# Splitting the bf16 copy of the first LayerNorm between ScalarE and VectorE, and moving its buffer so that the first FFN weights can load early

**Profiler page.** How to read it: one execution, slowest core, us unless ns; L and a number is a source line. 1 busy time by engine, 2 the same in 40 slices (tenths; PEclk the granted TensorE clock), 3 DMA queues, 4 the chain that set the end, 5 groups by cost and what they waited for, 6 DMA issues and landing times.

```text
span 2852.3 us, 27999 instructions; the slowest of 8 cores (2829.1 to 2852.3 us)
## 1 busy us (share of the span) xinstructions
PE 2416.7 (85%) x10080; PEld 907.8 (32%) x10080; DVE 546.7 (19%) x760; ACT 656.4 (23%) x1131; POOL 162.3 (6%) x304
## 2 busy tenths in 40 slices
PE   3878758888899997947999999999999997978793
PEld 1323211111212222323444444444444443433341
DVE  1111356554333222130000000000000000010002
ACT  1222224455555650052111111111111100000001
POOL 1211111100000000000000000000000000000000
PEclk9889957898999998968999999999999998989897
DMA  8964553320000002022222222222222144546453
GB/s 233 251 197 153 167 172 116 116 89 15 1 1 1 1 1 89 30 89 100 70 67 69 72 67 68 73 67 68 73 67 68 52 142 146 145 139 190 140 154 126
DMA packets 96461, 276.70 MB, mean 97 GB/s; under 512 B 11716, under 2 KB 11844, under 8 KB 91976
## 3 DMA queue, kind: packets, MB, share of 16 engines
q0 software_dynamic: 37968, 156.26, 17.9%
q1 hardware_dynamic: 58360, 118.65, 13.4%
HBM read 224.54 MB, written 50.33 MB: 96 GB/s over the span
## 4 chain that ended last, share of the span: by engine, by line
PE 76%; DMA 7%; ACT 6%; DVE 6%; issue 4%; POOL 0%; ACTq 0%; DVEq 0%; POOLq 0%; SPq 0%
PE pb L177 74%; DMA GA<-XBT 3%; PE pb L179 2%; DMA GA<-X1S 2%; ACT GA L426 2%; DVE pb L423 2%; ACT GA L663 1%; DMA W2P<-GA 1%; ACT GA L240 1%; DVE GA L244 1%; DMA GA<-W2P 1%; DVE GA L464 1%; ACT GA L551 1%; ACT GA L558 1%; DVE GA L723 0%
## 5 line engine op out<-in xcount | busy, mean ns | idle before, releaser
L177 PE MATMUL pb<-GA 128*128 128x512 bf16 x8576 | 2064.1, 389 | 222.5 <-ACT GA L426 51.1
L177 PEld LDWEIGHTS pb<-GA 128*128 128x128 bf16 x8576 | 795.9, 99 | 1347.4 <-issue 527.2
L426 ACT ACTIVATE GA<-pb 128x512 bf16<-128x512 f32 x576 | 340.8, 597 | 328.0 <-PE pb L177 225.4
L177 PE MATMUL pb<-GA,CB 128*1 128x512 bf16 (+1 forms) x704 | 273.1, 403 | 2.8 <-DVE GA L643 2.8
L663 ACT ACTIVATE GA<-pb 128x512 bf16<-128x512 f32 x128 | 69.6, 595 | 840.5 <-PE pb L177 840.5
L643 DVE TENSOR_TENSOR GA<-GA,pb 128x512 bf16<-128x512 f32 x128 | 82.3, 685 | 911.3 <-ACT GA L640 883.5
L179 PE MATMUL pb<-GA,CB 64*64 64x512 bf16 x512 | 104.8, 427 | 82.5 <-ACT GA L240 52.8
L177 PEld LDWEIGHTS pb<-GA,CB 128*1 128x1 bf16 (+1 forms) x704 | 58.0, 82 | 277.3 <-issue 262.4
L423 DVE TENSOR_TENSOR pb<-pb,GA 128x512 f32<-128x512 f32 x128 | 88.6, 698 | 290.5 <-PE pb L177 282.8
L244 DVE CAST GA<-pb 128x512 bf16<-128x512 f32 x128 | 82.6, 686 | 273.2 <-PE pb L179 271.9
L723 DVE TENSOR_TENSOR GA<-pb,GA 128x512 f32<-128x512 f32 x32 | 20.6, 686 | 496.8 <-PE pb L177 438.2
(11 more groups left out here) (47 smaller groups left out, 392.1 us busy)
## 6 DMA issues: line engine op xcount, KB each, us to landing
GA<-W2P SPq DMA_DIRECT2D x256, 256.0 KB, 2.7
GA<-W2T POOLq DMA_DIRECT2D x128, 256.0 KB, 4.9
W2P<-GA SPq DMA_DIRECT2D x128, 256.0 KB, 5.3
GA<-W1S POOLq DMA_DIRECT2D x64, 512.0 KB, 3.7
GA<-W3S POOLq DMA_DIRECT2D x64, 512.0 KB, 3.9
GA<-XBT POOLq DMA_DIRECT2D x8, 2048.0 KB, 14.9
GA<-WQS POOLq DMA_DIRECT2D x4, 2048.0 KB, 11.2
GA<-XOWN SPq DMA_DIRECT2D x1, 8192.0 KB, 34.9
```

Source lines behind the costliest of these rows:

```text
L177: return e.matmul(out, lhsT, rhs, start=start, stop=stop, skip_group_check=True)
L426: texp = em.op("s", lambda e, qp=qp, slot=slot: e.activation(pbuf[slot], qp[:], AF.Exp, scale=SC), waits=_mx(dep, pbuf_rd[slot]))
```

**Starting point.**

| what | us |
|---|---|
| timed runs of the kernel | 2857.74 and 3147.08 |
| the profiled execution's own time | 2853.81 |
| its span (slowest core; the cores span 2829.1 to 2852.3) | 2852.3 |
| TensorE / ScalarE / VectorE busy | 2416.7 / 656.4 / 546.7 |
| 1226 to 1304 (LayerNorm loop): TensorE / ScalarE / VectorE busy | 20.32 / 52.38 / 24.68 |
| 1324 to 2260 (FFN, first part): TensorE busy, granted clock | 891.07, 1.00 |
| 2260 to 2852 (FFN, second part): TensorE busy, granted clock | 484.87, 0.91 |

**Computes.**

```python
# x: (2, 4096, 2048) float32; 16 query heads, one shared K/V head, width 128
x = _layernorm(x + attn(x, Wq, bq, Wk, bk, Wv, bv, Wo, bo))   # mask: pos_s < pos_t
hidden = fwht(silu(x @ W1.T) * (x @ W3.T))                     # hidden width 8192
x = _layernorm(x + hidden @ W2.T)
```

**Patch.**

`x1tm` moves to a free part of GA (from `O_KSQ`, 120832, up to 129024, just below `O_B`). The bf16 copy is two instructions: columns 0 to 1023 on ScalarE, 1024 to 2047 on VectorE. The first two groups of transposes wait for the first half, the last two for the second. The first loads of W1 and W3, into both buffers of each, wait only for the last matmuls of the output projection.

```diff
-        x1tm = [vb(O_C + i * 4096, 2048) for i in range(2)]
+        x1tm = [vb(O_KSQ + i * 4096, 2048) for i in range(2)]
...
-            ct = em.op("s", lambda e, k=k: e.copy(x1tm[k % 2], S1[k % 2]),
-                       waits=_mx(nm, x1tm_rd[k % 2]))
-            s1_rd[k % 2] = _mx(sp, ct)
+            ct0 = em.op("s", lambda e, k=k: e.copy(
+                x1tm[k % 2][:, 0:1024], S1[k % 2][:, 0:1024]),
+                waits=_mx(nm, x1tm_rd[k % 2]))
+            ct1 = em.op("v", lambda e, k=k: e.tensor_copy(
+                x1tm[k % 2][:, 1024:2048], S1[k % 2][:, 1024:2048]),
+                waits=_mx(nm, x1tm_rd[k % 2]))
+            s1_rd[k % 2] = _mx(sp, ct0, ct1)
...
-                        waits=_mx(ct, x1ps_rd[bank], tCB) if ci == 0 else (),
+                        waits=_mx(ct0 if c4 < 2 else ct1,
+                                  x1ps_rd[bank], tCB) if ci == 0 else (),
...
-        w1_rd = [_mx(tX1T, x1tm_rd[0], x1tm_rd[1]), _mx(tX1T, x1tm_rd[0], x1tm_rd[1])]
-        w3_rd = [_mx(tX1T), _mx(tX1T)]
+        w1_rd = [_mx(wo_rd[0], wo_rd[1]), _mx(wo_rd[0], wo_rd[1])]
+        w3_rd = [_mx(wo_rd[0], wo_rd[1]), _mx(wo_rd[0], wo_rd[1])]
```

**After the run.** The edit hardly moved the run time (-0.48%).

Timed side by side on one chip, the kernel with the change took 2848.08 us (median of 11 runs), the kernel before 2860.31 us (10 runs); the ratio is 0.9952 with a 95% interval of 0.9941 to 0.9964, that is 10 to 17 us less.

A forecast was written before the change was run, and what follows sets the result against it. ScalarE was taken to bound the LayerNorm loop, TensorE the stages after it. Gains of 7.6 us (copy) and 4.7 us (loads), less about 0.5, some 12 us, led from about 2856 us to 2844 us, range 2834 to 2855.

The forecast's parts named there:

- ScalarE bounds the loop, and the copy lies in its chain: LayerNorm loop between output projection and FFN: ScalarE bounds it, 8.54 us a block, with the whole 1.91 us bf16 copy in the chain.
- Halving the copy saves 0.95 us a block, 7.6 in all: LayerNorm loop: halving ScalarE's bf16 copy takes about 0.95 us out of each of 8 blocks, 7.6 us.
- VectorE needs at most 1.37 us for its half, and its statistics then nearly tie with ScalarE: LayerNorm loop: VectorE's copy, statistics and aggregation take 4.1 us, ScalarE asks some 4.2 us after; 0 to 2 us off.
- The early loads give 4.7 us: Loop to FFN: weights load during the loop, so the first matmul follows the last PSUM copy by about 0.15 us.
- sharing the DMA engines with the stores: During the LayerNorm loop: the stores and four weight loads share the DMA engines with much to spare.
- Nothing later gives it back: After the handover to the FFN: the gain of some 12 us stays, since TensorE is the bound there.
- a lower clock in the second part of the FFN: FFN's second part: TensorE granted 0.88 instead of 0.91 over 592 us would cost up to 20 us, ending at 2864 us.

**Why the prediction was right.**

The kernel became 0.48% faster (ratio 0.9952, 0.9941 to 0.9964), 2848.08 us where 2844 us and some 12 us of gain had been forecast. The main cause: two stretches of the critical path between the output projection and the FFN became shorter. The LayerNorm loop went from 71.7 to 65.2 us on every core because ScalarE copies half as many columns to bf16 (1.05 instead of 1.90 us in each of 8 blocks), and the time from the loop's last PSUM copy to the FFN's first SiLU went from 16.0 to 11.5 us in the mean because the first W1 load no longer stands in it. Together 10.9 us.

The forecast added up 7.6 us for the copy, 4.7 us for the loads and took off 0.5 us for VectorE's statistics; the traces show 6.5 and 4.4 us, and nothing to take off. So the mechanism was right, and the total came out close partly by luck: the copy's share was 1.1 us too high, and the 0.5 us taken off without need made up for some of it.

- **ScalarE bounds the loop, and the copy lies in its chain.** Right. The block shortened by 0.85 us (8.54 to 7.69), which is what the copy shortened (1.90 to 1.05 us). With the split put in alone and the weight loads left late, the loop was 65.2 to 65.3 us too.
- **Halving the copy saves 0.95 us a block, 7.6 in all.** The size was off. Half the columns took 1.05 us and not 0.95: 1.90 us for 2048 columns and 1.05 for 1024 leave some 0.2 us that does not shrink with the columns. That makes 8 x 0.85 = 6.8 us, and one small VectorE operation of the third block started 0.35 us late, which leaves 6.5. It did so on all 8 cores, and again on all 8 with the split put in alone, but not with VectorE's half copied twice or three times; the profile does not show why.
- **VectorE needs at most 1.37 us for its half, and its statistics then nearly tie with ScalarE.** This term was mis-sized. The bound was taken from a copy of 512 columns out of PSUM at 686 ns; 1024 columns from SBUF to SBUF took 0.69 us. So there was no tie but 0.6 us of reserve: with VectorE's half copied twice a block took 7.89 us instead of 7.74, copied three times 8.63 us, and there ScalarE's next step, the logarithm of the variance, waited 0.84 us for the statistics. The order of events was as forecast; the 0 to 2 us taken off for it were not needed.
- **The early loads give 4.7 us.** Right for the wait itself: from the start of the last PSUM copy to the first FFN matmul it went from 5.48 to 0.74 us on the slowest cores, and from 5.5 to 0.8 us in the mean of the 8 cores, 4.7 less. With the loads moved early alone, the stretch from last copy to first SiLU shortened by 5.2 us in the mean and the loop stayed at 71.7 to 71.8 us, so sharing the DMA engines with the stores cost the loop nothing; in the full change the stretch shortened by 4.4. The differences from 4.7 are mainly TensorE's clock, which the sum had left out (below).
- **Nothing later gives it back.** Right: from the first SiLU to the last Hadamard copy it is 972.3 to 972.6 us in both kernels, and the rest 558 to 565 us in both. What could have made the kernel slower, a lower clock in the second part of the FFN, did not come about.

The 10.9 us of the traces lie within the 10 to 17 us of the times. Whether the 2.8 us up to the middle of that interval are scatter or gain is open. In times, neither part could be shown alone: the ratios were 1.0015 (0.9985 to 1.0045) for the split and 0.9994 (0.9949 to 1.0040) for the early loads, where the traces show 6.5 and 5.2 us. The first interval even leaves out the gain that 6.5 us would be (0.9977). What is said about the two parts rests on stage lengths in one trace of each kernel, which for the loop agree within 0.1 us on all 8 cores. In the one execution traced with the split alone, the slowest core had lost up to 40 us against its neighbours before the loop began, at a lower granted clock.

How TensorE's clock enters: in the loop, where TensorE is busy for some 17 of 65 us, it is granted 0.50, the lower of its two levels (1.2 GHz), and it is still there when the FFN begins. The windows view from just before the FFN's first matmul, first core 1 of the kernel before (first matmul about 1297), then core 7 of the kernel after (1298.4), then core 1 of the kernel after (1289.7); each row gives the window in us, its length, the busy us of TensorE's matmuls, its weight loads, VectorE, ScalarE and GpSimd with the number of instructions, and then the clock, the third figure from the end:

```profile
1297.00:1299.00 2.00, 2.00 (x6) 0.71 (x6) 0.00 (x0) 0.00 (x0) 0.63 (x2) 0.50 0.78 213
1299.00:1301.00 2.00, 2.00 (x6) 0.71 (x5) 0.00 (x0) 0.00 (x0) 0.00 (x0) 0.50 1.02 408
1301.00:1303.00 2.00, 2.00 (x9) 0.83 (x8) 0.00 (x0) 0.00 (x0) 0.00 (x0) 0.81 0.42 172
1303.00:1307.00 4.00, 4.00 (x20) 1.82 (x19) 0.00 (x0) 0.78 (x1) 0.03 (x1) 1.00 0.00 1
```

```profile
1298.30:1300.30 2.00, 1.93 (x5) 0.73 (x6) 0.00 (x0) 0.00 (x0) 0.00 (x0) 0.50 0.00 0
1300.30:1302.30 2.00, 2.00 (x7) 0.73 (x6) 0.00 (x0) 0.00 (x0) 0.00 (x0) 0.68 0.00 0
1302.30:1304.30 2.00, 2.00 (x11) 0.93 (x10) 0.00 (x0) 0.00 (x0) 0.00 (x0) 1.00 0.00 0
```

```profile
1289.70:1291.70 2.00, 2.00 (x5) 0.70 (x6) 0.00 (x0) 0.00 (x0) 0.00 (x0) 0.50 0.00 0
1291.70:1293.70 2.00, 2.00 (x6) 0.73 (x5) 0.00 (x0) 0.00 (x0) 0.00 (x0) 0.50 0.00 0
1293.70:1295.70 2.00, 2.00 (x6) 0.69 (x5) 0.00 (x0) 0.00 (x0) 0.00 (x0) 0.54 0.00 0
1295.70:1299.70 4.00, 4.00 (x21) 1.77 (x19) 0.00 (x0) 0.20 (x1) 0.00 (x0) 1.00 0.00 0
```

Both kernels start the FFN at half clock and do 5 to 7 matmuls in 2 us until the upper level (2.4 GHz) is granted, then 10 or 11. On core 7 of after that came within 4 us of the start, on core 1 about 6 us after it. From the last PSUM copy to the first SiLU these two take 10.6 and 11.8 us, so the moment of the rise moves the gain by about 1.2 us from core to core. Windows of 0.5 us on all 48 cores of the six traced kernels (before, after and four test variants) bear this out. From the last PSUM copy to the first SiLU a core takes the wait before the first matmul, 8.0 to 8.2 us of work, and half of the time that it spends at the lower level, which was 2.5 to 6.0 us. In the mean that time was 4.6 us before, 5.1 us with the change and 3.3 us with the loads early alone, and the wait was 5.5, 0.8 and 1.0 us. So in the full change the clock took about 0.3 us from the 4.7 us (4.4 are left), and with the loads early alone it gave 0.7 us on top of 4.5 (5.2 in all). Why the rise comes sooner on one core than on another is open.

**What to carry to other kernels.**

When one engine runs a serial chain between two matmul stages, add up its instructions per block and move the part that another engine can do in its idle time; then check what that engine does next, for its own work must still be ready when it is asked for (here 0.6 us were left). Look for buffers whose place alone makes a load wait: moving 8 KB per partition let four loads be issued some 60 us before their use, which was worth two thirds of what the split gave. For gains under half a per cent compare the lengths of the stages on all cores, not spans or a few times.

**What the runs showed of the hardware that was not expected.**

- A float32 to bf16 copy on VectorE from SBUF to SBUF took 0.69 us for 1024 columns; out of PSUM the same time went into 512 columns (686 ns). The Trainium skill, "VectorE: DVE Perf Modes", section "Mode 2×_2P — use both read ports for one tensor", says that a copy within SBUF can read one tensor through both ports, also with float32, and that PSUM has one read port for VectorE. The trace agrees: twice the columns in the same time, though here the copy also changes the type to bf16.
- On ScalarE the same kind of copy took 1.05 us for 1024 columns and 1.90 us for 2048: halving the columns saved 45%, not half.
- A VectorE copy that waited on VectorE's own copy before it started 0.80 us after that one (0.69 us of work); the next block's statistics, which had no such wait, started 0.61 us after that copy's start.
- In one and the same execution the cores reached the end of the output projection up to 40 us apart (1221.4 and 1261.5 us) with the same instructions; between 200 and 300 us the granted clocks of these two cores were 1.00 and 0.77. Why the one core was granted less is open.
- After the LayerNorm loop, spent at a granted clock of 0.50, TensorE stayed at the lower level for 2.5 to 6.0 us of the FFN's matmuls, depending on the core, and each us of it cost the next stage half a us.
